# Projections of the first token chunk, multiplied in slices as x tiles and K weights arrive

**Profile.** One profiled execution on the slowest core, in us unless ns is written; L12 is line 12 of the kernel. 1 busy time (PEld: TensorE's weight loads), 2 busy tenths in 40 slices (PEclk: granted clock), 3 DMA queues, 4 the chain that ended last, 5 costly groups with the idle time before them and its releaser, 6 DMA issues.

```text
span 2829.2 us, 48955 instructions; the slowest of 8 cores (2817.2 to 2829.2 us)
## 1 busy us (share of the span) xinstructions
PE 2715.9 (96%) x15152; PEld 1361.9 (48%) x15152; DVE 1988.9 (70%) x3402; ACT 1073.9 (38%) x2090; POOL 681.0 (24%) x972
## 2 busy tenths in 40 slices
PE   4999999999998999899999999999999999999999
PEld 2445555555555555544444444444444444444444
DVE  5645566677787777628977677677778776776776
ACT  4546666777777777622112012021021020120210
POOL 1001112123322222322530320311325403203113
PEclk9999999999999999999999999999999999999999
DMA  9553545543342232667854444446998644444457
GB/s 201 137 129 53 95 78 89 98 80 72 70 76 46 50 58 52 114 128 163 172 101 85 82 88 90 90 90 139 174 171 173 127 85 87 90 90 90 86 107 151
DMA packets 97737, 293.81 MB, mean 104 GB/s; under 512 B 13264, under 2 KB 24528, under 8 KB 94672
## 3 DMA queue, kind: packets, MB, share of 16 engines
q0 software_dynamic: 63552, 222.33, 45.2%
q1 hardware_dynamic: 32352, 68.17, 8.6%
q10 hardware_dynamic: 1584, 0.18, 0.0%
HBM read 474.14 MB, written 29.36 MB: 178 GB/s over the span
## 4 chain that ended last, share of the span: by engine, by line
PE 86%; DVE 4%; issue 3%; DMA 3%; ACT 3%; DVEq 0%; POOL 0%; ACTq 0%; POOLq 0%; SPq 0%
PE sc L1347 26%; PE ps L1347 26%; PE ps L1153 8%; PE ps L1242 5%; PE sc L1265 4%; PE ps L1303 3%; PE ps L1286 3%; PE sc L1173 3%; PE sc L1272 3%; PE sc L1242 2%; PE sc L1198 2%; DVE statS L769 2%; DMA ar<-x 1%; DMA xnT<-w 1%; PE sc L1215 1%
## 5 line engine op out<-in xcount | busy, mean ns | idle before, releaser
L1347 PE MATMUL sc<-ar,xnT 128*128 128x512 f16 (+1 forms) x2560 | 566.1, 380 | 4.2 <-DVE xnT L823 2.3
L1347 PE MATMUL ps<-ar,xnT 128*128 128x512 f16 (+1 forms) x2560 | 563.0, 379 | 0.0
L769 DVE TENSOR_REDUCE statS<-sc 128x1 f32<-128x1024 f32 (+7 forms) x384 | 349.8, 911 | 241.5 <-PE sc L1272 185.2
L835 DVE TENSOR_TENSOR xnT<-xnT 128x1024 bf16<-128x1024 bf16 x640 | 491.7, 769 | 7.5 <-DMA xnT<-w 7.5
L1347 PEld LDWEIGHTS sc<-ar,xnT 128*128 128x128 bf16 x2560 | 250.3, 98 | 309.7 <-issue 11.0
L1347 PEld LDWEIGHTS ps<-ar,xnT 128*128 128x128 bf16 x2560 | 250.5, 98 | 302.0
L1446 POOL DMA_DIRECT2D xnT<-w x256 | 138.5, 544 | 689.7 <-PE sc L1347 354.0
L1153 PE MATMUL ps<-xnT,ar 128*128 128x512 f16 x1024 | 237.9, 381 | 10.2 <-ACT tmp L1018 10.2
L1265 PE MATMUL sc<-ar 128*128 128x512 bf16 (+3 forms) x640 | 211.9, 347 | 34.4 <-ACT ar L1071 24.1
L1071 ACT ACTIVATE ar<-sc,statS 128x768 bf16<-128x768 f32 (+7 forms) x256 | 206.5, 807 | 94.0 <-DVE statS L769 93.5
L1347 PE MATMUL ps<-xnT 128*128 128x512 f16 x1024 | 228.2, 381 | 2.9 <-DVE tmp L859 2.2
(11 more groups left out here) (137 smaller groups left out, 3701.5 us busy)
## 6 DMA issues: line engine op xcount, KB each, us to landing
xnT<-w POOLq DMA_DIRECT2D x256, 512.0 KB, 6.9
ar<-wq POOLq DMA_DIRECT2D x64, 512.0 KB, 5.4
ar<-wo POOLq DMA_DIRECT2D x62, 512.0 KB, 5.2
ar<-x SPq DMA_DIRECT2D x16, 1024.0 KB, 8.1
ar<-xT SPq DMA_DIRECT2D x48, 256.0 KB, 8.2
outT<-ar SPq DMA_DIRECT2D x48, 256.0 KB, 5.8
y1sp<-tmp POOLq DMA_DIRECT2D x64, 128.0 KB, 5.3
ex<-y1sp SPq DMA_DIRECT2D x64, 128.0 KB, 8.2
```

What stands on the lines that cost most here:

```text
L769: e.tensor_reduce(stat(u, 2 * r + (a > 0)), scb[pc % 2][:, 0:b - a], axis=AX.X, op=ALU.max, negate=True).then_inc(s_max, 1)
L835: e.tensor_tensor(wsum(i), wblk(U, x), wblk(U, y), op).then_inc(s_ws, 1)
L1347: mm = e.matmul(corner(U, bank), left[:, k * 128:(k + 1) * 128], x, start=(k == 0 and not adds), stop=(k == 7), skip_group_check=adds)
```

**Timings so far.**

| | before |
|---|---|
| time, median of 3 runs | 2835.74 us (2830.31 to 3123.61) |
| the profiled execution's own time | 2830.72 us |
| its span, slowest core (0) | 2829.2 us |
| spans of the 8 cores | 2817.2 to 2829.2 us |
| TensorE (PE) busy | 2715.9 us, 96% |
| VectorE (DVE) busy | 1988.9 us, 70% |
| ScalarE (ACT) busy | 1073.9 us, 38% |
| chain that ended last: PE | 86% |
| chain that ended last: DMA | 3% |

**Task.**

```python
def ln(x):                       # over the last axis, eps 1e-5
    return (x - x.mean(-1)) / sqrt(x.var(-1) + eps)

xn = ln(x)                       # x: (8, 2048, 2048) float32
# attention, 16 heads of 128, 4 K/V heads
q, k, v = xn @ Wq.T, xn @ Wk.T, xn @ Wv.T
q, k = rope(rms_norm(q)), rope(rms_norm(k))
Rq, Rk = xn @ Wrq.T, xn @ Wrk.T  # 12 heads of 32, a score bias
bias = Rq @ Rk.T                 # heads 0 to 3 made symmetric, scaled by head
attn = softmax(causal(q @ k.T / sqrt(128) + bias))
a = (attn @ v) @ Wo.T
# feed-forward, 8192 hidden
f = gelu(xn @ W0.T + b0) @ W1.T + b1
return x + a + f
```

**Change tried.** The x tiles 0 to 3 get four staging buffers, the third and fourth of them in space that the K chain uses only later; from tile 4 on the loads alternate between buffers 0 and 1. Tile 4's load waits for the third K weight block. A new function, `early_k`, runs a K group of the first chunk on a range of its tiles, so that pieces of 128, 256 and 384 columns are multiplied between the transposes of tiles 0 to 3. The order of x loads, the banks of the ten groups (a fifth bank, ps[5], for the first R group), the slot at which the K chain of the first chunk runs on ScalarE and VectorE (`lag`), the slot of its RMS matmul on TensorE, and the slots of the first chunk's transposes (4, 5, 7, 9 for 2, 4, 6, 8) change with it. The cosine and sine tables are loaded after the first R block instead of after the second K block. Work in matmul columns is the same.

```diff
@@ -150,7 +150,7 @@
     xnT = EC(nc.sbuf_tensor("xnT", [128, NEC * S], F16))
     xnP = xnT[:, :].bitcast(BF16)
     ar = EC(nc.sbuf_tensor("ar", [128, ARENA], BF16))
-    xst = ar[:, XS_O:XS_O + 2 * 4096].bitcast(F32)
+    xst = [ar[:, o:o + 4096].bitcast(F32) for o in (XS_O, XS_O + 4096, P_O, P_O + 4096)]
     tmp = EC(nc.sbuf_tensor("tmp", [128, 6 * 1024], BF16))
     ex = EC(nc.sbuf_tensor("ex", [128, 3 * 1024 + NY * 512], BF16))
     arh = ar[:, :].bitcast(F16)
...
@@ -278,6 +278,8 @@
     s_out = [sem("corner%s_stored" % c) for c in ("11", "12", "21", "22")]
 
     LN_SLOT = {0: 0, 2: 1, 4: 2, 6: 3}
+    EARLY_SLOT = {4: 0, 5: 1, 7: 2, 9: 3}
+    LATE_SLOT = {2: 0, 4: 1, 6: 2, 8: 3}
 
     def xn(ec, t):
 
@@ -399,8 +401,26 @@
 
         return at.rearrange("p (r x) -> p r x", x=1).to_broadcast([128, 2, 2])
 
+    def feed(t):
+
+
+        return t if t < 4 else t % 2
+
+    def feed_landed(t):
+
+        return s_feed[feed(t)], 16 if t < 4 else 16 * (t // 2)
+
+    def group_bank(G):
+
+
+        return ps[G] if G < 4 else ps[5] if G == 4 else ps[(G - 1) % 4]
+
+    def lag(c):
+
+        return 2 if c else 1
+
     def v_bank(tt):
-        return ps[tt % 4] if tt < 4 else ps[1 + tt % 2 * 2]
+        return ps[(tt + 1) % 4] if tt < 4 else ps[1 + tt % 2 * 2]
 
     def late_bank(i):
 
@@ -541,10 +561,11 @@
 
     def sync_program(e):
         for t in range(NT):
-            if t >= 2:
-                e.wait_ge(s_norm, t - 1)
-            e.dma_start(xst[:, t % 2 * 2048:(t % 2 + 1) * 2048],
-                        d_x[t * 128:(t + 1) * 128, :]).then_inc(s_feed[t % 2], 16)
+            if t == 4:
+                e.wait_ge(s_wload[2], 16)
+            if t >= 4:
+                e.wait_ge(s_norm, t - 1 if t >= 6 else t - 3)
+            e.dma_start(xst[feed(t)], d_x[t * 128:(t + 1) * 128, :]).then_inc(s_feed[feed(t)], 16)
         for half in range(2):
             e.wait_ge(s_xev[half], NT)
         for c in range(2):
@@ -616,9 +637,8 @@
         step = 0
 
         def normalise(t):
-            f, a = t, ln_at(t)
-            xs = xst[:, f % 2 * 2048:(f % 2 + 1) * 2048]
-            e.wait_ge(s_feed[f % 2], 16 * (f // 2 + 1))
+            a, xs = ln_at(t), xst[feed(t)]
+            e.wait_ge(*feed_landed(t))
             if t >= 2:
                 e.wait_ge(s_norm, t - 1)
             e.reduce_sum(lnS[:, a:a + 1], xs, axis=AX.X).then_inc(s_sum, 1)
...
@@ -663,7 +683,7 @@
                     if n >= 3:
                         e.wait_ge(s_kt1, n - 2)
                         e.wait_ge(s_kt2, n - 2)
-                    e.scalar_tensor_tensor(ar[:, raw:raw + 512], ps[(10 * c + k) % 4][:, :], knwS[:, 0:1],
+                    e.scalar_tensor_tensor(ar[:, raw:raw + 512], group_bank(10 * c + k), knwS[:, 0:1],
                                            krs[:, n % 2 * 512:(n % 2 + 1) * 512],
                                            ALU.mult, ALU.mult).then_inc(s_kraw, 1)
                     e.wait_ge(s_kraw, n + 1)
@@ -673,8 +693,8 @@
                         e.wait_ge(s_kT, n - 2)
                     e.tensor_tensor(ar[:, t1:t1 + 512], ar[:, raw:raw + 512],
                                     ar[:, tab_at(c):tab_at(c) + 512], ALU.mult).then_inc(s_kt1, 1)
-                if 4 <= s <= 7:
-                    k = s - 4
+                if lag(c) + 2 <= s < lag(c) + 6:
+                    k = s - lag(c) - 2
                     n = 4 * c + k
                     t1 = KT1_O + n % 3 * 512
                     raw = KRAW_O + n % 3 * 512
...
@@ -964,7 +984,7 @@
                                  scale=cstS[:, C_NEGH:C_NEGH + 1]).then_inc(s_krs, 1)
                 if s >= 4 and c < 3:
                     e.wait_ge(s_kr, 10 * c + s + 1)
-                    evict_r(s - 4, c, ps[(10 * c + s) % 4])
+                    evict_r(s - 4, c, group_bank(10 * c + s))
 
         def late_r(i):
 
@@ -1122,9 +1142,10 @@
 
         def bank_free(G):
 
-            if G < 4:
+            if G < 5:
                 return
-            c, s = (G - 4) // 10, (G - 4) % 10
+            before = G - 4 if G >= 9 else G - 5
+            c, s = before // 10, before % 10
             if s < 4:
                 e.wait_ge(s_kraw, 4 * c + s + 1)
             else:
@@ -1155,41 +1176,65 @@
             if hi == NEC:
                 mm.then_inc(s_qmm, 1)
 
-        for t in range(4):
-            transpose_xn(t)
+        def early_k(k, lo, hi):
+
+            e.wait_ge(s_wload[k], 16)
+            for half in range(2):
+                e.wait_ge(s_xev[half], hi)
+                for ec in range(8 * half, 8 * half + 8):
+                    wo = WB_O + k * 2048 + ec * 128
+                    mm = e.matmul(group_bank(k)[:, lo * 128:hi * 128], ar[:, wo:wo + 128],
+                                  xnT[:, xn(ec, lo * 128):xn(ec, lo * 128) + (hi - lo) * 128],
+                                  start=(ec == 0), stop=(ec == NEC - 1))
+            if hi == 4:
+                mm.then_inc(s_kr, 1)
+
+        transpose_xn(0)
+        transpose_xn(1)
+        early_k(0, 0, 2)
+        transpose_xn(2)
+        early_k(1, 0, 2)
+        early_k(0, 2, 3)
+        early_k(1, 2, 3)
+        transpose_xn(3)
+        early_k(2, 0, 3)
+        for k in (0, 1, 2):
+            early_k(k, 3, 4)
+        early_k(3, 0, 4)
         for c in range(NSC):
             for half in range(2):
                 e.wait_ge(s_xev[half], 4 * (c + 1))
             for s in range(10):
                 G = 10 * c + s
-                if c == 0 and s < 4:
-                    e.wait_ge(s_wload[s], 16)
-                elif c == 0:
+                if c == 0 and s >= 4:
                     e.wait_ge(s_rload[s - 4], 16)
                 wo = WB_O + s * 2048 if s < 4 else AT_O + (s - 4) * 2048
-                if c < 3 or s < 4:
+                if c == 0 and s < 4:
+                    pass
+                elif c < 3 or s < 4:
                     bank_free(G)
                     for ec in range(NEC):
-                        mm = e.matmul(ps[G % 4][:, :], ar[:, wo + ec * 128:wo + (ec + 1) * 128],
+                        mm = e.matmul(group_bank(G), ar[:, wo + ec * 128:wo + (ec + 1) * 128],
                                       xnT[:, xn(ec, c * 512):xn(ec, c * 512) + 512],
                                       start=(ec == 0), stop=(ec == NEC - 1))
                     mm.then_inc(s_kr, 1)
                 elif s == 5:
                     query(0)
-                if 2 <= s <= 5:
-                    n = 4 * c + s - 2
+                d = 2 if c else 3
+                if d <= s < d + 4:
+                    n = 4 * c + s - d
                     qs = KQSQ_O + n % 3 * 512
                     e.wait_ge(s_kqs, n + 1)
                     if n:
                         e.wait_ge(s_kln, n)
                     e.matmul(ps[4], onesmS[:, :], ar[:, qs:qs + 512],
                              start=True, stop=True).then_inc(s_kdm, 1)
-                if c < NSC - 1 and s - 2 in LN_SLOT:
-                    transpose_xn(4 * (c + 1) + LN_SLOT[s - 2])
+                if c < NSC - 1 and s in (EARLY_SLOT if c == 0 else LATE_SLOT):
+                    transpose_xn(4 * (c + 1) + (EARLY_SLOT if c == 0 else LATE_SLOT)[s])
 
         def value(tt, lo=0, hi=NEC):
             if tt < 4:
-                e.wait_ge(s_kraw, (15, 16, 13, 14)[tt])
+                e.wait_ge(s_kraw, 13 + tt)
             elif lo == 0:
                 e.wait_ge(s_vev, tt - 1)
             for ec in range(lo, hi):
@@ -1478,17 +1523,17 @@
                         y1s[o % 4]).then_inc(s_y1st[o % 4], 16)
 
         def x_here(t):
-            e.wait_ge(s_feed[t % 2], 16 * (t // 2 + 1))
+            e.wait_ge(*feed_landed(t))
 
         for k in range(4):
             x_here(k)
             load(k)
-            if k == 1:
-                tables(0)
         for i in range(6):
             x_here((3, 4, 4, 5, 5, 6)[i])
             src = d_wrq[i, :, :, :] if i < 3 else d_wrk[i - 3, :, :, :]
             e.dma_start(ar[:, AT_O + i * 2048:AT_O + (i + 1) * 2048], src).then_inc(s_rload[i], 16)
+            if i == 0:
+                tables(0)
         tables(1)
         load(8)
         for i in range(2, 5):
```

More of the change, by code:

```diff
@@ L195, in build @@
     s_const = sem("const_loaded")
-    s_feed = [sem("feed0_loaded"), sem("feed1_loaded")]
+    s_feed = [sem("feed%d_loaded" % i) for i in range(4)]
     s_tab = [sem("tables%d_loaded" % c) for c in range(2)]
@@ L656, in vector_program @@
                     evict_xn(4 * (c + 1) + LN_SLOT[s - 3])
-                if 2 <= s <= 5:
-                    k = s - 2
+                if lag(c) <= s < lag(c) + 4:
+                    k = s - lag(c)
                     n = 4 * c + k
@@ L898, in normalise @@
         def normalise(t):
-            f, a = t, ln_at(t)
-            e.wait_ge(s_feed[f % 2], 16 * (f // 2 + 1))
+            a = ln_at(t)
+            e.wait_ge(*feed_landed(t))
             if t >= 2:
@@ L904, in normalise @@
                 e.wait_ge(s_sq, t)
```

(8 more changed lines are left out.)

**Predicted.** The prediction took DMA to bound the second chunk's start: tile 7 at about 72 us, then normalising, transposes and copies, near 78.5 instead of 86.5. 2835.7 - 8 = 2828, set at 2827 us by before's median; range 2818 to 2836.

**Effect.** The edit cost 0.76% of the run time.

| | before | after |
|---|---|---|
| ratio of the times, 95% interval | 1 | 1.0076 (1.0048 to 1.0104) |
| the profiled execution's own time | 2830.72 us | 2857.05 us |
| its span, slowest core (0 in both) | 2829.2 us | 2855.5 us |
| spans of the 8 cores | 2817.2 to 2829.2 us | 2842.6 to 2855.5 us |
| TensorE busy | 2715.9 us | 2715.4 us |

The ratio is 21.5 us of 2836 (13.6 to 29.5).

A forecast was written before the change was run, and what follows sets the result against it.

The forecast's parts named there:

- pieces of K fill TensorE's idle time before 40.8 us: First chunk's start: some 17 us of K matmuls go where TensorE multiplied nothing before 40.8 us.
- Four buffers keep the queues full: x tile loads at the start: four buffers keep the DMA queues full but bring tile 7 little earlier.
- The rival named for the other side: Start: loads in flight delay R blocks and tile 7 some 12 us, R groups run at lower clock; 2840 us; no own chance.
- the sum: Before the second chunk: 13.9 MB at 0.20 MB per us, about 72 us with the start; then normalising, transposes, copies: near 78.5 us.
- DMA sets the start of the second chunk once TensorE is fed early: First 90 us: DMA engines are the limit, TensorE has caught up when tile 7 lands, second chunk starts near 78.5 us.
- no reordering shortens that: Loads before the second chunk: 13.9 MB takes 70 us, about 72 with the start, in any order.
- the 8: Second chunk's start: gain of 8 us, from 86.5 to 78.5 us, carried unchanged to the end.
- the later chunks carry a shift of the second chunk on: Chunks 1 to 3: they keep their order, so the 8 us gain reaches the end unchanged.

**Why the prediction was wrong.**

The change was forecast to save 8 us (2827 us, 2818 to 2836); it cost 21.5.

- **The main cause: the first transpose waits for ten small constants, and four x tiles at the start hold those back.** TensorE's program begins with one wait for all ten loads. The forecast let pieces of K fill TensorE's idle time before 40.8 us and had no term for this wait; its loads were x tiles, weights and tables, without the constants. In the kernel before, the wait cost nothing: the constants had landed at 13.7 us and tile 0's normalisation released the first transpose at 15.4. With four 1 MB tiles queued at once (through at 24 us; then weights and two more x tiles stood beside the constants) the last constant landed at 43.9 us, the first transpose moved from 15.4 to 44.1 us and the second chunk from 86.5 to 106.0, which is 19.5 us of the loss on core 0 (20.7 in the mean of the eight cores). With the third and fourth tile issued behind the constants, and all else of the change kept, the first transpose was at 15.8 us and the second chunk at 82.1. With the identity matrix loaded first, and the transposes waiting for it alone, while all four tiles were in flight, the second chunk started at 83.0 and the time was that of the kernel before (ratio 0.9985, 0.9954 to 1.0015).
- **"Four buffers keep the queues full" was true and was the harm.** The queues were full already: from 15.4 to 44 us the DMA share is 1.00 at 209 GB/s, before it was 1.00 at 205 up to 40.8. The constants are 0.18 MB in 1584 packets, and while the x tiles are being moved about one small packet passes for each large one (306 to 303 from 8 to 16 us). The four buffers alone, put into the kernel before, gave a first transpose at 39.5 us, and the slowest of cores 0 to 3 took 12.7 us more.
- **The rival named for the other side was half the story.** It had loads in flight delay each other, but the R blocks and tile 7 by 12 us, with the lower clock for R, and 2840 us. The measured delay was of the smallest loads, by 30 us, at a point the sum had no term for. The lower clock cost little: the last two R groups took 2.4 us more by it (granted clock 0.74), where one R group of the kernel before took 1.7 more (0.68).
- **That DMA sets the start of the second chunk once TensorE is fed early was wrong too.** The sum was tile 7's landing at 72 us (13.9 MB at 0.20 MB per us, "no reordering shortens that"), 5.3 us to normalise it and 1.5 us to transpose and copy, so 78.5. In the kernel with the identity loaded first tile 7 landed at 63.0 us on core 0, with 13.7 MB moved at 217 GB/s (in the kernel before, cores 1, 2, 5 and 7 had moved 219 to 236 GB/s from 15.4 to 40.8 us, so core 0's 205 was no limit). It waited 10.6 us for VectorE; in the kernel before it had landed at 68.4 and waited 5.9. VectorE takes up tiles 4 to 7 at 43.8, 51.7, 63.2 and 73.6 us, and from tile 4 on the chain that ended last runs through ScalarE and VectorE, which do the K norm and rotation between the tiles, and not through a DMA. Tile 7 is taken up 0.7 us earlier than in the kernel before, and its transposes stand behind the last two R groups (73.0 to 79.9 us). On core 0 that leaves 3.5 us of the 8; over the eight cores the second chunk starts at 83.8 us, in the kernel before at 83.9, so nothing is left of them.
- **What held:** the slices of K fill idle time of TensorE at no cost of their own that a run shows, and the later chunks carry a shift of the second chunk on: on core 0 it is 19.5 us at 106 us and 19.5 us at the first V group (186.87 to 206.41). That it goes unchanged to the end is not shown.
- **Left open:** the profiled pair differs by 26.3 us in span, 6.8 more than that shift. In the feed-forward of that run core 0's TensorE waits 6.6 us for one VectorE line that cost 2.2 before, and core 2, 1.6 us at another place; no experiment was made on it. All of TensorE's waits from 1290 us to the end are 5.4 us in the mean of the eight cores before and 8.9 after, but 8.6 in the kernel with the identity first, whose second chunk starts as early as that of before: they don't follow from the shift. The interval of the time, 13.6 to 29.5 us, holds both 19.5 and 26.3.

**What to carry to other kernels.**

Before loads are moved to the start, list every wait of the engine that is to be fed earlier, and ask which small load could become the last. A one-time wait that costs nothing in the profile before, because another releaser came 1.7 us later, can become the longest one (here 44.1 us). Give what the first instruction needs (here one 32 KB identity) its own semaphore and an early place in the queue, and await the rest where each is used (VectorE, which still awaited all of it before tile 4, stood 4.8 to 7.5 us for it on four cores); then ask which in-order engine sets the pace next, since filling idle time of one engine gains only up to that.

**What the runs showed of the hardware that was not expected.**

- A small load's time to land depends on the packets queued beside it far more than on its bytes: the same 32 KB mask took 5.9 us with two 1 MB tiles ahead, 15.0 with three and 35.5 with four (on all eight cores 5.2 to 6.8, 14.4 to 19.1 and 34.8 to 36.9). With four ahead and the identity issued before the other small loads it took 20.6 to 22.4 us on four cores and 36.0 to 37.0 on the other four.
- On core 0 the last of the ten constants landed 35.5 us after its issue where the one before it took 21.1. With the last one dropped, the new last one took 34.6 us on core 0, 35.9 to 37.3 on six others and 21.6 on core 3. What is late is a few packets: from 32 to 42 us six or seven small ones passed in every 2 us. The cause was not found.
- Issuing the last of them held ScalarE's own queue for 3.39 us, against 0.64 before (on all eight cores 2.6 to 3.8 and 0.45 to 0.76), and put its first table load off from 9.04 to 11.92 us (below). With four tiles ahead but ten small loads in place of eleven, the last issue took 0.5 to 0.8 us.

```profile
8.38 3.39 ACTq L937 DMA_DIRECT2D maskS<-maskbuf  x1
...
11.92 1.28 ACT L925 ACT_TABLE_LOAD   x1 [11.92 <-issue]
```
